# Two graph attention layers on one core: the moves of layer 1 feature tiles, the split of the compares and the layer 0 scaling at other places in the order

**Profile.** How to read it: one execution, slowest core, us unless ns; L and a number is a source line. 1 busy time by engine, 2 the same in 40 slices (tenths; PEclk the granted TensorE clock), 3 DMA queues, 4 the chain that set the end, 5 groups by cost and what they waited for, 6 DMA issues and landing times.

```text
span 3104.5 us, 60563 instructions
## 1 busy us (share of the span) xinstructions
PE 2583.7 (83%) x22166; PEld 2305.3 (74%) x22166; DVE 1978.1 (64%) x3342; ACT 1660.9 (54%) x3170; POOL 1361.4 (44%) x1757
## 2 busy tenths in 40 slices
PE   5987899878988799887998879988799887997586
PEld 3875788767887588875887768877688776887576
DVE  1545766567664676647766467665666656667986
ACT  3134455744556455555555555565555655555564
POOL 2112444435444254443544434444344443446566
PEclk9998999989999899998999989999899999999799
DMA  7661243233342344322443224423244232211110
GB/s 132 71 85 38 35 70 69 56 66 47 67 68 48 61 62 72 69 43 49 73 72 59 50 41 73 72 56 60 35 73 72 52 69 35 45 35 41 45 54 19
DMA packets 332958, 181.38 MB, mean 58 GB/s; under 512 B 278240, under 2 KB 279392, under 8 KB 332640
## 3 DMA queue, kind: packets, MB, share of 16 engines
q1 hardware_dynamic: 314208, 143.64, 21.1%
q0 software_dynamic: 18432, 33.56, 12.4%
HBM read 193.60 MB, written 50.66 MB: 79 GB/s over the span
## 4 chain that ended last, share of the span: by engine, by line
PE 50%; DVE 18%; ACT 18%; issue 9%; POOL 2%; DVEq 1%; DMA 0%; ACTq 0%; SPq 0%; POOLq 0%
PE accA L1002 21%; PE accB L1018 12%; ACT shared L779 11%; PE accB L1024 8%; DVE shared L1274 4%; DVE shared L1254 3%; PE misc_ps L910 3%; PE accA L885 3%; DVE shared L1210 2%; ACT shared L619 2%; DVE xb L1235 2%; DVE xb L1242 1%; DVE stats L1058 1%; DVE split L1131 1%; ACT Sw L699 1%
## 5 line engine op out<-in xcount | busy, mean ns | idle before, releaser
L779 ACT ACTIVATE shared<-Rb,dd 128x512 int8<-128x512 f32 x1616 | 1017.9, 716 | 540.2 <-DVE shared L1274 539.6
L1002 PE MATMUL accA<-S,shared 128*128 128x257 f32 x4096 | 1038.4, 408 | 202.8 <-DVE shared L1210 179.2
L1018 PE MATMUL accB<-Sw,shared 128*128 128x195 bf16 x7680 | 995.3, 253 | 169.7 <-DVE shared L1278 87.5
L1002 PEld LDWEIGHTS accA<-S,shared 128*128 128x128 f32 x4096 | 809.5, 203 | 348.7 <-DVE shared L1210 207.4
L1018 PEld LDWEIGHTS accB<-Sw,shared 128*128 128x128 fp8e4 x7680 | 650.7, 100 | 232.2 <-issue 199.7
L1024 PE MATMUL accB<-Sv,shared 128*128 128x130 f16 x7680 | 774.5, 225 | 0.0
L1024 PEld LDWEIGHTS accB<-Sv,shared 128*128 128x128 fp8e4 x7680 | 587.5, 100 | 2.2
L551 POOL TENSOR_SCALAR shared<-shared 128x260 f32<-128x260 f32 x128 | 126.2, 986 | 929.2 <-ACT shared L809 913.6
L1210 DVE SCALAR_TENSOR_TENSOR shared<-Rb,dd,mask 128x512 f32<-128x512 f32 x512 | 445.8, 896 | 124.7 <-PE accA L1002 90.2
L1274 DVE TENSOR_TENSOR shared<-shared,mask 128x512 uint32<-128x512 uint32 x512 | 393.1, 768 | 185.8 <-ACT shared L779 180.6
L1278 DVE TENSOR_TENSOR shared<-shared,mask 128x512 uint32<-128x512 uint32 x512 | 414.9, 810 | 13.6
(11 more groups left out here) (106 smaller groups left out, 2499.3 us busy)
## 6 DMA issues: line engine op xcount, KB each, us to landing
Rb<-R_dram SPq DMA_DIRECT2D x160, 256.0 KB, 3.6
adj_bytes<-in_adj POOLq DMA_DIRECT2D x128, 256.0 KB, 5.3
xb<-in_x SPq DMA_DIRECT2D x32, 512.0 KB, 4.8
out<-xb SPq DMA_DIRECT2D x32, 512.0 KB, 3.6
mask<-adj_bytes SPq DMA_TRANSPOSE x256, 4.1
shared<-in_W SPq DMA_DIRECT2D x2, 256.0 KB, 3.2
R_dram<-R_rows SPq DMA_DIRECT2D x8, 32.0 KB, 1.8
shared<-in_a SPq DMA_DIRECT2D x8, 0.2 KB, 11.7
```

Source lines behind the costliest of these rows:

```text
L779: last = nc.scalar.activation(cmp[:, slot, jj // 2, of_pair(jj % 2, 0, CI)], Rb[:, h, :], ACT.Sign, bias=w[1][:, JG * g + jj, h:h + 1], sc ...
L1002: last = nc.tensor.matmul(accA[:, k, 0:F + 1], tiles[:, j % RING, k * P:(k + 1) * P], S0[:, j, 0:F + 1], start=j == 0, stop=j == NJ - 1)
L1018: nc.tensor.matmul(acc[:, bank, col:col + NS], bits[:, g % BRING, 1, jj // 2, of_pair(jj % 2, k * P, P)], Sw[:, j, h, :, :].rearrange("p a ...
```

**Timings so far.**

- time, 3 runs: 3108.42, 3108.48, 3108.95 us (median 3108.48)
- the profiled execution: its own time: 3106.31 us
- its span, first to last instruction: 3104.5 us
- busy: PE, DVE, ACT, POOL: 83%, 64%, 54%, 44% of the span
- chain that ended last, by engine: PE 50%, DVE 18%, ACT 18%, issue 9%
- mean granted TensorE clock: 0.936
- one batch of the loop: 378.9 us

**Reference program.**

```python
def _L0_gnn_ref(x, adj, W, a_src, a_dst):          # one head of 256 columns
    h = jnp.einsum('bnf,of->bno', x, W)
    e = leaky_relu((h @ a_src)[:, :, None] + (h @ a_dst)[:, None, :], 0.2)
    alpha = softmax(where(adj == 0, NEG_INF, e), axis=-1)
    return jnp.einsum('bij,bjo->bio', alpha, h)
# _L1_gnn_ref: the same with a bias b and H = 4 heads of 64 columns each
h = jnp.maximum(_layernorm(x, axis=-1), 0.0)       # x: (8, 2048, 256), adj: (8, 2048, 2048)
x = x + _L0_gnn_ref(h, adj, L0_gnn_W, L0_gnn_a_src, L0_gnn_a_dst)
h = jnp.maximum(_layernorm(x, axis=-1), 0.0)
x = x + _L1_gnn_ref(h, adj, L1_gnn_W, L1_gnn_b, L1_gnn_a)
return x
```

**Patch.**

`order` now puts the moves of a step later. Before, MV 0 stood right ahead of G(2,0), MV 1 behind G(2,2), MV 2 behind A15 and ahead of G(3,0). Now F1 0 stands ahead of A7, F1 2 behind G(2,3); MV 0 stands behind G(2,1), MV 1 behind A12, MV 2 behind G(3,1). T1 1 and Y1 1 stand behind G(2,2) instead of ahead of it. VectorE's compares: in step AB1 groups 10 and 13 go to ScalarE; in step G groups 6, 8 and 12 come to VectorE and group 7 goes to ScalarE. ScalarE scales two quarters of S0 right behind ROWS in step G (before: one, behind G(3,3)) and two instead of three in slot_f. In slot_f VectorE's LS 0, LF 1 and LS 1 stand one A tile later or more.

```diff
-    AB_FIRST_GROUPS = [10, 13]
+    G_GROUPS = [0, 1, 4, 6, 8, 10, 12, 13]
     B_GROUPS = [0, 1, 4, 7, 10, 13]
...
             if last:
-                events += a[0] + a[1] + [("F1", 2)] * feats + a[2] + a[3] + [("MV", 2)] * feats + [("EA",)] * do_a + g[0]
-                events += [("F1", 3)] * feats + g[1] + load + g[2] + g[3] + st * (not do_b)
+                events += a[0] + [("MV", 1)] * feats + a[1] + a[2] + a[3] + [("EA",)] * do_a + g[0] + [("F1", 3)] * feats
+                events += g[1] + [("MV", 2)] * feats + load + g[2] + g[3] + st * (not do_b)
                 events += [("X1", 0)] * (do_a and do_b) + [("MV", 3)] * feats + eb
...
-                n1, y1 = [("N1", 0)] * (feats and h == 1), [("T1", 0), ("Y1", 0), ("N1", 1)] * (feats and h == 1)
-                f0, m0 = [("F1", 0)] * (feats and h == 1), [("MV", 0)] * (feats and h == 2)
-                f1, m1 = [("F1", 1)] * (feats and h == 2), [("MV", 1)] * (feats and h == 2)
-                y2 = [("T1", 1), ("Y1", 1)] * (feats and h == 2)
-                events += early * (not do_b) + n1 + a[0] + a[1] + m0 + g[0] + f1 + g[1] + y1 + a[2] + load + y2 + g[2]
-                events += m1 + a[3] + f0 + st + g[3] + early * do_b + eb
+                on1, on2 = feats and h == 1, feats and h == 2
+                events += early * (not do_b) + [("N1", 0)] * on1 + a[0] + a[1] + g[0] + [("F1", 1)] * on2 + g[1]
+                events += [("T1", 0), ("Y1", 0), ("N1", 1)] * on1 + [("MV", 0)] * on2 + a[2] + load + g[2]
+                events += [("F1", 0)] * on1 + [("T1", 1), ("Y1", 1)] * on2 + a[3] + st + g[3] + [("F1", 2)] * on2
+                events += early * do_b + eb
...
-        vec = {"A": [], "AB1": AB_FIRST_GROUPS, "AB": AB_GROUPS, "G": B_GROUPS, "B": B_GROUPS}[kind]
+        vec = {"A": [], "AB1": [], "AB": AB_GROUPS, "G": G_GROUPS, "B": B_GROUPS}[kind]
...
-                          ("G", 2, 2), ("G", 2, 3), ("EB", 2), ("EX",), ("N1", 0), ("G", 3, 0), ("ROWS",), ("G", 3, 1),
-                          ("Y1", 0), ("N1", 1), ("G", 3, 2), ("G", 3, 3), ("SC",), ("EB", 3)]
+                          ("G", 2, 2), ("G", 2, 3), ("EB", 2), ("EX",), ("N1", 0), ("G", 3, 0), ("ROWS",), ("SC",), ("G", 3, 1),
+                          ("Y1", 0), ("N1", 1), ("G", 3, 2), ("G", 3, 3), ("EB", 3)]
...
                     elif e[0] == "SC":
                         scale_features(0)
+                        scale_features(1)
...
-                          ("SHIFT",), ("W", 0), ("A", 6), ("MEANL",), ("A", 7), ("LF", 0), ("A", 8), ("LS", 0), ("A", 9),
-                          ("W", 1), ("A", 10), ("LF", 1), ("A", 11), ("LS", 1)] + [("A", j) for j in range(12, NJ)]
+                          ("SHIFT",), ("W", 0), ("A", 6), ("MEANL",), ("A", 7), ("LF", 0), ("A", 8), ("A", 9), ("LS", 0), ("A", 10),
+                          ("W", 1), ("A", 11), ("A", 12), ("LF", 1), ("A", 13), ("LS", 1), ("A", 14), ("A", 15)]
```

More of the change, by code:

```diff
@@ L263, in compares_before @@
             before = []
-            for ab, last in zip(compared("AB"), compared("B")):
-                a_batch = len(ab) * (NC - 1) + len(last)
-                before.append(a_batch * b + (len(last if kind == "B" else ab) * (c - 1) - a_batch))
+            for first, ab, g, last in zip(*[compared(k) for k in ("AB1", "AB", "G", "B")]):
+                a_batch = len(first) + (NC - 2) * len(ab) + len(g)
+                if kind == "B":
+                    before.append(a_batch * (B - 1) + len(last) * (c - 1))
+                else:
+                    before.append(a_batch * b + ((len(first) + (c - 2) * len(ab) if c > 1 else 0) - a_batch))
             return before
@@ L725, in features @@
                 move_rows(b, 0)
+                scale_features(1)
                 if b == 0:
-                    for t in range(1, NC):
+                    for t in range(2, NC):
                         scale_features(t)
```

**Estimate beforehand.** TensorE, busy 83%, bounds most stretches; the rest is its waits. Terms sum to +8.8 us a batch, 52.8 over six batches plus 2.6 in the eighth: 55.4 off, forecast 3052 us, range 3003 to 3090.

**Outcome.** Faster: a run takes 3.7% less time than it did.

| | before | after |
|---|---|---|
| time, median (4 runs each) | 3108.45 us (3108.29 to 3108.95) | 2993.39 us (2990.20 to 2998.43) |
| span of the profiled execution | 3104.5 us | 2992.9 us |
| mean granted TensorE clock | 0.936 | 0.952 |
| one batch, A0 to A0, mean of the third to the sixth | 378.9 us | 362.1 us |

The ratio is 0.9631 (95% interval 0.9614 to 0.9648). The change takes 115 us off, where 55 were forecast: the sign is right, and the time lies outside the range of 3003 to 3090.

What follows compares the result with a forecast made beforehand.

Steps and rivals of the forecast that it cites:

- A wait also costs clock: TensorE runs at half speed after longer waits: every new wait above 2 us priced with 1.6 us more, zero as other end.
- term 1: F1 2 in three steps a batch: TensorE waits 2.7 us for Y1 1, with the clock 4.3 each: -12.9 us a batch.
- term 2: EB 2 and EB 1 in time: G(0,1) at two edges starts earlier, +3.8 a batch; wait at G(2,0) goes, +3.6.
- term 3: Edge into step G: G(0,0) at T + 12.8 in place of T + 17.7, less 1.6 for the clock: +3.3 us.
- first rival: No half speed behind the new waits: about 2995 us, with half of them 3020; chance 0.18.
- Term 4: Step G: shorter waits at feature matmuls, transposes and G(3,0); VectorE's two extra sets of compares cost nothing: +8.2 us a batch.
- second rival: The edges give nothing because VectorE's chain from X1 needs 3 us more: 3108 to 3112 us; chance 0.11.
- Term 5: Step AB1: compares 10 and 13 fit in ScalarE's 9 us idle ahead of group 14: nothing gained or lost.
- Term 6: slot_f: TensorE's waits at A9 and A12 go, the GpSimd block falls on A10 and A14: +2.8 us a batch.
- third rival: T1 1 waits for MV 1 in three steps: slower, 3136 us at 4 us beyond the 6 us cover; chance 0.11.

Runs made afterwards that it cites:

- y1_after15: The changed kernel with ScalarE's copy Y1 1 one place later, behind the compares of group 15, in steps AB1 and AB: 3062.55 us.
- moves_alone: The kernel before with only the new order of moves, feature matmuls and Y1 1; compares, scaling and slot_f as before: 3032.03 us.
- slotf_alone: The kernel before with only LS 0, LF 1 and LS 1 later in slot_f: 3085.87 us.
- scaling_alone: The kernel before with only the scaling of layer 0's features moved forward: 3107.61 us.
- compares_alone: The kernel before with only the new split of the compares in AB1 and step G: 3093.80 us.
- y1_first: The changed kernel with ScalarE's copy Y1 1 ahead of the compares of group 14 in steps AB1 and AB: 2944.43 us.
- y1_meanl: As y1_first, and in step G VectorE's MEANL ahead of its compares of group 13: 2941.82 us.

**Why the prediction was wrong, by its own steps.**

For one batch of the loop, in us (gain positive):

| term | forecast | trace of after |
|---|---|---|
| 1. F1 2 | -12.9 | -7.4 (3 x 2.48) |
| 2. the two edges | +3.8 | +7.6 (23.0 - 18.1, 22.6 - 18.3, less 1.6 of clock behind the first) |
| 2. G(2,0) | +3.6 | +3.6 (both waits gone) |
| 3. into step G | +3.3 | +6.0 (17.7 - 11.7) |
| 4. step G | +8.2 | +3.9 (76.6 - 72.7) |
| 6. slot_f | +2.8 | +2.4 and +3.3 in two batches |
| sum | +8.8 | +16.6 with the mean of the two; the batch itself 378.9 - 362.1 = 16.8 |

**The step that failed is "A wait also costs clock".** It put 1.6 us behind every new wait above 2 us. The size was about right where it applied: 1.6 us behind G(0,1) at 1115.63, some 1.9 behind each 4.93 us of y1_after15. The rule for when it applies was wrong. I charged six waits a batch; one was followed, G(0,1) behind AB1. The five others are 3 x 1.6 in term 1, 1.6 in term 2 and 1.6 in term 3, 8.0 us. In term 3 the rule itself did not fail: the wait there, G(0,0) at 1259.64, came out at 1.73 us, below the 2 us from which I charged, so there the length was too high. At the other four, 6.4 us a batch, waits above 2 us went free. In the earlier trace rows every wait of 2.29 us and more had been followed; in the whole profile of before it is 40 waits of 2.0 to 3.0 us out of 40, and none of the 69 between 1.0 and 1.8. Forty out of forty looked like a rule about length. But they were a few places repeated in seven batches each, and the new waits stood at other places. The first rival, no half speed behind the new waits, said 2995; the time is 2993, as near as that partly by luck, since one of its six waits was followed and other terms were off. I gave it 0.18 on the ground that those 40 waits spoke against it.

**Two more errors cancelled, by luck: one of 4.0 us, one of 4.3.** VectorE's chain from X1 to the bits of G(0,1) took 17.0 us (1174.54 to 1191.54), not the 18.1 I allowed, so G(0,1) came at T + 18.2 instead of T + 19.3; the same chain into step G was 1.1 us shorter, and F1 2 waited 2.48 for 2.7. Together 4.0 us a batch of gain unforeseen. (The recorded 16.2 us of work and 2.8 of wait do not add up to 19.3; measured are 15.8 and 15.9 of work, 2.3 and 2.4 of wait.) The second rival had it the other way round, and the edges gave more than the main forecast. Its recorded price doesn't follow from its own terms either: 3052 + 63 is 3115, not 3108 to 3112.

**Term 4 was 4.3 us too high.** TensorE in step G of after, where it stood idle, against the earlier trace rows:

```profile
1259.64 0.50 PE L1022 MATMUL accB<-Sw,shared 128*128 128x195 bf16 x4 [1.73 <-ACT shared L812]
...
1273.38 1.79 PE L889 MATMUL accA<-WT,shared 128*128 128x258 f32 x7 [0.49 <-ACT S L658]
...
1284.75 1.57 PE L889 MATMUL accA<-WT,shared 128*128 128x258 f32 x6 [2.12 <-ACT S L658]
...
1312.69 0.50 PE L1022 MATMUL accB<-Sw,shared 128*128 128x195 bf16 x4 [0.99 <-ACT shared L812]
...
1316.52 0.33 PE L944 MATMUL misc_ps<-ident,R 128*128 128x128 f32 x1 [1.40 <-DVE mean_h L1116]
...
1332.28 1.22 PE L1006 MATMUL accA<-S,shared 128*128 128x257 f32 x2 [4.98 <-DVE shared L1214]
```

The waits that I named shrank as forecast: 2.94 to 0.49, 2.29 to 0.99, with their half speed. Two I had not named came. First, MEANL now stands behind VectorE's compares of group 13, N and S of it and their predecessors, two sets of compares more than before, and ends at 1316.47; the matmul for ROWS waits 1.40 us for it. "VectorE pays two more sets of compares ... nothing on the path" was wrong for this one reader. Second, A0 of the next slot_f waits 4.98 us instead of 3.73. VectorE stands idle in front of it:

```profile
1316.06 0.41 DVE L1116 TENSOR_SCALAR mean_h<-misc_ps 128x258 f32<-128x258 f32 x1
...
1326.08 0.43 DVE L1079 TENSOR_TENSOR S<-misc_ps,bias 128x264 f32<-128x264 f32 x1 [2.79 <-PE misc_ps L914]
1331.27 0.95 DVE L1214 SCALAR_TENSOR_TENSOR shared<-Rb,dd,mask 128x512 f32<-128x512 f32 x1 [4.76 <-issue]
```

The profile names no releaser. This is where the loop over the batches closes; at A0 of the eighth batch, behind the loop's last turn, TensorE waits 0.05 us in both kernels. Inside the loop the wait varies between batches of one profile, 3.3 to 5.0 us in after and 3.5 to 3.7 in before. The experiments narrow down what makes it longer: with the old split of the compares (moves_alone, slotf_alone, scaling_alone) it is 3.3 to 3.6, in compares_alone 3.8 to 4.7, in y1_first 4.0 to 5.0, and in y1_meanl, where only MEANL stands earlier, 3.5 to 3.8. So the growth came with the new split of the compares, and it goes when MEANL stands earlier. By what way MEANL reaches A0 was not tested and stays open. Further, the transposes ahead of the feature matmuls, for which I had forecast a gain of 0.9 us, still take 1.91 us.

**Term 5 was put at nothing and costs 2.6 us.** With groups 10 and 13 of AB1 at ScalarE its compares 14 wait for N of group 12; with the two at VectorE they wait for N of group 11, F1 2 of AB1 does not wait, and the step takes 92.0 us for 94.6 (moves_alone against after). The sum did not miss these microseconds, because term 1 had counted the wait in all three steps, but it gave them to the wrong cause.

**The rest held.** Term 6 and the block that moves with it came out as described. The scaling costs nothing. The third rival, MV 1 too late, did not come: no T1 1 waits for it.

**What to carry to other kernels.**

When a move is put off so that it no longer blocks an engine's queue, look at what its own supplier now stands behind: here one copy on ScalarE, placed one set of compares earlier, was worth another 49 us. Price a new wait at its length, and keep the half-speed surcharge as an end of the range unless a wait at that very place was seen to be followed. With an unchanged number of matmuls, the difference of TensorE's busy totals says how much of a gain is clock, to some 7 us in these runs.

**What the runs showed of the hardware.**

Waits of TensorE between 2.0 and 3.0 us are followed by half speed at some places of a program and not at others, and nearly always the same way again: in two further executions of after 46 and 45 of 48 waits went as in the first. At one and the same place, F1 2, a wait of 2.48 us was followed 2 times out of 21, one of 2.96 us 11 of 21, one of 4.93 us 21 of 21. None of the waits between 1.0 and 1.8 us was followed (69 in before, 49 in after).
